# Unread identity matmuls added to TensorE's waits in a macaron transformer kernel

## The edit

Matmuls of the 128x128 identity with itself are added, each into columns of a PSUM bank whose contents nobody reads at that time. They carry no wait and signal nothing, so they run as soon as PE comes to them; PE comes to the wait behind them only when they are issued.

```diff
+            def stay_busy(bank, n):
+                for _ in range(n):
+                    nc.tensor.matmul(bank[:, 0:P], ident, ident, start=True, stop=True)
...
                                                 start=True, stop=True)
                 last.then_inc(bt_ps, 1)
+                stay_busy(S[1], 6)
                 for n in range(TPS):
                     pe.wait_ge(ln["h_ready"], n + 1)
                     last = nc.tensor.transpose(FB[:, P * n:P * (n + 1)], h[:, n, :], ident)
                 last.then_inc(zT_ps, 1)
+                stay_busy(S[1], 3)
                 pe.wait_ge(zT_ready, 1)
                 project(0)
...
+            FILL = {"xnT": 5, "gate": 2, "lin": 6, "out": 3}
             for part, k, g in program_order(T, "PE", not first):
                 l, t = divmod(g, T)
+                if first and g == 0 and part == "qkv" and k:
+                    stay_busy(O, 3)
+                if first and g == 0 and part == "rot":
+                    stay_busy(O, 2)
+                if first and g == T * DEPTH - 1 and part in FILL:
+                    stay_busy(O, FILL[part])
...
                 elif part == "xnT":
+                    if not first:
+                        stay_busy(O, 3)
                     pe.wait_ge(f_free, N_F * g + XNT)
                     nc.tensor.transpose(FB[:, 0:P], hs[:, g % 2, :], ident).then_inc(f_ps, 1)
```

## The program it belongs to

```python
def transformer(x):                       # DEPTH 6, 16 heads of 64, window 32
    for i in range(6):
        x = attn_layer(shift_tokens(x), Wqkv[i], q_scale[i], k_scale[i], Wo[i]) + x
        x = ffn_layer(shift_tokens(x), ln_g[i], ln_b[i], W1[i], b1[i], W2[i], b2[i]) + x
    return x
# attn_layer: q, k, v = x @ Wqkv; q and k l2-normed, scaled and rotated;
#   softmax(8 q k^T + window mask) v over this window of 32 and the one before; @ Wo
# ffn_layer: layernorm; hg = xn @ W1 + b1; (a * gelu(gate)) @ W2 + b2, inner width 341

x = x + 0.5 * transformer(layernorm(x))
x = x + alibi_attention(layernorm(x))     # 16 heads of 8 over all 512 tokens
x = x + 0.5 * transformer(layernorm(x))
```

## Baseline

| quantity | value |
|---|---|
| time, median of 3 runs | 905.56 us (904.96 to 909.76) |
| the profiled execution, its own time | 905.21 us |
| its span, slowest core (core 3) | 903.4 us |
| spans of the eight cores | 897.4 to 903.4 us |
| mean granted TensorE clock of a core | 0.965 to 0.974 |
| PE busy | 818.3 us, 91% |
| VectorE busy | 787.7 us, 87% |
| ScalarE busy | 795.2 us, 88% |
| GpSimd busy | 631.3 us, 70% |

### Its profile

How to read it: one execution, slowest core, us unless ns; L and a number is a source line. 1 busy time by engine, 2 the same in 40 slices (tenths; PEclk the granted TensorE clock), 3 DMA queues, 4 the chain that set the end, 5 groups by cost and what they waited for, 6 DMA issues and landing times.

```text
span 903.4 us, 28586 instructions; the slowest of 8 cores (897.4 to 903.4 us)
## 1 busy us (share of the span) xinstructions
PE 818.3 (91%) x9905; PEld 682.6 (76%) x9905; DVE 787.7 (87%) x2952; ACT 795.2 (88%) x2527; POOL 631.3 (70%) x701
## 2 busy tenths in 40 slices
PE   2799999999999999999778997989999989999985
PEld 1478888888888888887655675877777778777774
DVE  6999999999999999997439999898898998889972
ACT  2599999999999999999538788998999999989983
POOL 3888888888888888786246027777887777865650
PEclk9899999999999999999959999999999999999997
DMA  8522333323233234232041007124225242232110
GB/s 214 142 68 54 87 83 90 82 81 97 61 97 102 63 92 104 58 81 55 1 126 32 2 2 192 42 61 109 53 72 138 73 107 57 60 92 59 37 35 6
DMA packets 52969, 69.30 MB, mean 77 GB/s; under 512 B 17117, under 2 KB 37338, under 8 KB 52826
## 3 DMA queue, kind: packets, MB, share of 16 engines
q1 hardware_dynamic: 52826, 67.47, 29.1%
HBM read 35.79 MB, written 0.20 MB: 40 GB/s over the span
## 4 chain that ended last, share of the span: by engine, by line
PE 23%; ACT 13%; issue 6%; DVE 5%; POOL 2%; DMA 1%; SPq 0%; ACTq 0%; DVEq 0%; POOLq 0%
PE f_psQ L1220 4%; ACT f_pr L902 4%; PE f_psTA L1230 2%; PE f_psO L1267 2%; PE f_psS L1243 2%; PE f_psO L1278 2%; PE f_psTP L1254 2%; ACT f_prT L909 2%; ACT L943 1%; PE f_psF L1301 1%; ACT f_sq L875 1%; ACT f_gate L949 1%; PE f_psTP L1329 1%; PE f_psF L1345 1%; PE f_psS L1319 1%
## 5 line engine op out<-in xcount | busy, mean ns | idle before, releaser
L902 ACT ACTIVATE f_pr<-f_pr,f_mn 128x96 f32<-128x96 f32 x672 | 243.5, 367 | 3.5 <-DVE f_mn L1060 3.5
L783 POOL TENSOR_TENSOR f_qk<-f_qk,f_swap 128x512 f32<-128x512 f32 x168 | 214.4, 1280 | 42.7 <-DVE f_swap L1033 42.6
L793 POOL TENSOR_TENSOR f_pr<-f_pr,f_rden 128x384 f32<-128x384 f32 x168 | 135.7, 827 | 71.9 <-DVE f_rden L1066 71.9
L1060 DVE CUSTOM_DVE_ANT_0 f_pr<-f_psS,mask,f_norms 128x96 f32<-128x96 f32 x672 | 174.8, 309 | 1.2 <-PE f_psS L1243 0.9
L789 POOL TENSOR_TENSOR f_qk<-f_qk,f_norms 128x512 f32<-128x512 f32 x84 | 87.5, 1043 | 66.0 <-DVE f_norms L1053 65.9
L1220 PE MATMUL f_psQ<-w_high,f_xs_high 128*128 128x512 f32 x252 | 121.0, 480 | 12.6 <-DVE f_xs_high L1005 7.1
L902 ACT ACTIVATION_READ_ACCUMULATOR f_pr<-f_pr,f_mn 128x1 f32 x672 | 130.2, 194 | 0.0
L1029 DVE TENSOR_TENSOR f_qk<-f_psQ,f_tabs 128x512 f32<-128x512 f32 x168 | 113.3, 674 | 3.7 <-ACT f_sq L875 3.6
L1033 DVE TENSOR_TENSOR f_swap<-f_psQ,f_tabs 128x512 f32<-128x512 f32 x168 | 114.3, 681 | 0.0
L1042 DVE TENSOR_REDUCE f_ss<-f_sq 128x8 f32<-128x512 f32 x168 | 113.2, 677 | 0.0
L1254 PE MATMUL f_psTP<-eye,f_pr 128*96 128x128 f32 x672 | 104.1, 278 | 7.9 <-ACT f_prT L909 3.6
(11 more groups left out here) (172 smaller groups left out, 1832.6 us busy)
## 6 DMA issues: line engine op xcount, KB each, us to landing
f_v_half<-f_v SPq DMA_DIRECT2D x42, 384.0 KB, 5.0
f_v_half<-f_v SPq DMA_DIRECT2D x42, 256.0 KB, 3.7
f_wstage<-in_L_ffn_Wqkv SPq DMA_DIRECT2D x24, 384.0 KB, 5.3
f_wo<-in_L_ffn_Wo SPq DMA_DIRECT2D x12, 512.0 KB, 5.9
f_wstage<-in_L_ffn_Wqkv SPq DMA_DIRECT2D x12, 512.0 KB, 6.5
f_w<-in_L_ffn_W SPq DMA_DIRECT2D x12, 341.0 KB
f_v_half<-f_v SPq DMA_DIRECT2D x30, 128.0 KB, 2.5
f_qk<-in_L_ffn_Wqkv SPq DMA_DIRECT2D x6, 256.0 KB, 9.1
```

Of the source, the lines that this page charges most:

```text
L783: nc.gpsimd.tensor_tensor(chunk, chunk, swap[:, k % 2, :], ALU.add).then_inc(rot_ready, 1)
L793: nc.gpsimd.tensor_tensor(group, group, rden[:, 4 * k:4 * k + 4].unsqueeze(2).broadcast_to([P, 4, KEYS]), ALU.mult).then_inc(p_ready, 1)
L902: last = nc.scalar.activation(pr[:, hd, :], pr[:, hd, :], ACT.Exp, scale=-1.0, bias=mn[:, hd:hd + 1], accum_out=row_sum[:, hd:hd + 1])
L1060: last = nc.vector.tensor_tensor_reduce(pr[:, hd, :], S[e][:, k % SU * KEYS:(k % SU + 1) * KEYS], const["mask"][:, int(t == 0), :], norms[ ...
```

## Measured

Change in run time: -0.81%.

The changed kernel takes 899.9 us (median; 897.4 us lowest) against 908.49 us for the kernel before, measured beside it on the same chip. The ratio is 0.9919, with a 95% interval of 0.9895 to 0.9943: faster by 0.8%. Two of its ten executions (944.8 and 978.8 us) were disturbed ones in which one die ran slower; the ratio leaves them out.

A forecast was written before the change was run, and what follows sets the result against it. PE was taken as busiest or nearly so in the second stage (92 of 100 us), though not the only limit. Gains of 4.3 + 2.1 + 0.5 + 0.6 = 7.5 us gave 898 us, range 893 to 902.5.

The forecast's parts named there:

- Three fillers fit into the wait of 0.93 us and delay nothing: Second stage, before each tile's transpose: three fillers need about 0.45 us and fit PE's idle 0.93 us without delay.
- Two thirds of the missing 6.4 us come back, 4.3 us: Second stage, 600 to 870 us: 6.4 us of clock are missing; two thirds counted as gain, 4.3 us.
- The end of stage one wins 2.1 us: Last tile of stage one, alone and serial: gate, lin and out each win 0.72 us at held clock, 2.1 us.
- ALiBi's preparation wins 0.5 us: ALiBi's preparation: six fillers delay by up to 1.5 us, projections may return 1 to 2.5 us; 0.5 us gained.
- The first tile wins 0.6 us: First tile, taken as bound by VectorE and the loads: 0.6 us gained.
- The strongest way to be slower: Clock dips stay, 54 second-stage fillers cost 4 us after hiding, preparation loses 1.5 us: 911 us; chance of slower 0.06.

## Review

### Why the prediction was right, and where it was not

898 us was forecast and 899.9 us measured (898.2 us, if the ratio is put on the 905.56 us from which the forecast started). The direction, the range and the main cause held; one part of the sum failed, the preparation of ALiBi. In what follows a filler is one of the added identity matmuls, the first stage is the part with four tiles and the second the part with ALiBi and three tiles.

The main cause is TensorE's clock in the second stage. Before, the granted clock fell to half for a few microseconds now and then, and the tile in flight took 20.2 to 20.4 us instead of 18.8 to 19.0; this happened 17 times on the eight cores and never after the change. The 17 distances between the transposes of the normalised tiles shrank from 318.2 to 314.5 us on the mean of the cores, the largest part of the 6.8 us that the spans lost. With only the three fillers a tile of the second stage the kernel took 902.05 us against 907.99 us; with all the others and not these it was not run. In the two kernels profiled without fillers there, 17 and 12 of these distances were over 20 us; in the six with any there, none was.

The Trainium skill, "TensorE: Matmul & The Clock Gate", section "What's actually happening", says that the halved clock is the default state and that activity releases it. The trace agrees: the same three fillers at a place where TensorE did not wait also held the clock at 1.00 from 600 to 870 us, with the wait of 0.95 us left as it was. At the end of the stage, where fewer tiles are in flight, the place did matter: in the last of the 17 distances the clock fell on six of eight cores with the fillers in that place, and on none with them in the wait.

Point by point:

- **Three fillers fit into the wait of 0.93 us and delay nothing.** Right, though their size was wrong. I took 0.45 us for three from the four transposes of 0.60 us; a float32 identity matmul is run as two, and three took 0.83 us. They fitted with 0.28 us to spare. With six a tile, 1.50 us, each steady tile grew by 0.13 us and the kernel took 902.61 us.
- **Two thirds of the missing 6.4 us come back, 4.3 us.** It was 3.7 us on the mean core: 3.0 us from the 17 long tiles and 1.0 us from the last distance, less 0.3 us that the first distance grew (18.4 to 18.7 us). The 6.4 us had been read on the slowest core, which had four long tiles where the mean is two; its distances alone were 6.3 us above those of the changed kernel. The time follows the slowest core, so evening out the cores counts too.
- **The end of stage one wins 2.1 us, 0.72 us for each of three matmul groups.** 1.70 us on the mean core and 2.0 us on the slowest. All three groups run at full clock, but behind the first (gate) the gelu now waits for ScalarE's table load of 1.28 us, which the slow matmuls had covered: from gate to the next group (lin) 0.43 us were won and not 0.72. The six fillers ahead of lin took 1.50 us, not the 0.9 us forecast for a wait of 0.96 us; they delayed nothing because the later gelu left room for them (it ended at 452.11 us, and lin started at 452.16). With only the fillers of the last tile of this stage the stretch took 5.89 us on every core instead of 7.3 to 7.9, and the kernel 906.03 us.
- **ALiBi's preparation wins 0.5 us.** This step failed: the fillers' cost was put too low and the clock they bring was taken to last. The six fillers took 2.93 us, not 1.5, on every core, because each is run as two matmuls and the clock was at half there, and they stand before transposes that had not waited. From the bias matmuls to the first projection took 7.0 us instead of 5.4, and 4.9 us in the kernel that left out just the nine fillers, where the bias matmuls ran faster too, so ahead of the first projection the nine fillers cost 2.1 us; the next projections, at a better clock, gave 1.55 us back (8.01 to 6.46 us). Then the clock fell again in the stretch from 476 to 500 us, where VectorE is the busiest engine (21.8 to 22.2 of 24 us), on all eight cores (0.86 to 0.93) instead of five. Without the nine fillers the kernel took 899.23 us, no slower than with them; the way from the bias matmuls to the second stage's first transpose of a normalised tile was 0.8 us shorter (110.6 against 111.4 us). Over all kernels measured, that way is 111.3 us in the two with these fillers and 110.5 us in the six without. So they gained nothing that shows, and a cost of about 0.8 us is likely but not settled, since the kernels without them vary from 109.9 to 111.1 us.
- **The first tile wins 0.6 us.** 1.0 us: 25.0 us in all three kernels with its fillers, 25.6 to 26.4 us in the five without. The rest of stage one, up to its last transpose of a normalised tile, took 409.9 us with them and 411.0 us without (means), and the forecast had nothing for it. These 1.1 us lie in two places, and in both the time goes with the clock. The way from there to the stage's first such transpose took 23.9 to 24.0 us on the 13 cores without these fillers whose clock stayed at 1.00 between 40 and 50 us, 24.2 to 25.4 us on the 27 whose clock fell, and 24.1 to 24.2 us on all 24 cores with these fillers, whose clock stayed. The last distance between two such transposes took 13.2 us where the clock was 1.00 between 435 and 445 us and 14.2 to 15.6 us where it fell, which it did on 24 of the 40 cores without the first tile's fillers and on 5 of the 24 with them. From before to after the first place gave 0.56 us and the second 0.68 us. Why the clock fell less often in the second place stays open: with only the fillers at the end of the stage it fell there on six of eight cores, and the first tile's fillers were not run alone. Two windows of the kernel before, core 0, where it fell, and core 1, where it did not (busy time of PE, PEld, DVE, ACT, POOL, then granted clock, DMA share, GB/s):

```profile
435.00:445.00 10.00, 8.20 (x63) 6.88 (x63) 3.14 (x13) 6.88 (x17) 2.57 (x4) 0.66 0.01 2
435.00:445.00 10.00, 6.97 (x98) 5.66 (x97) 4.52 (x16) 7.29 (x18) 2.57 (x4) 1.00 0.01 2
```

The strongest way to be slower named two conditions: that the clock falls stay, and that the 54 fillers of the second stage cost time. Neither came. But the second is real where the place is wrong: with three fillers a tile ahead of matmuls that did not wait, and no other fillers, each tile took 0.63 us more and the kernel 915.42 us, 0.9% slower than before although the clock was 1.00 from 600 to 870 us.

### What to carry to other kernels

Where the granted clock of a steady stretch is a little under 1.00, as 0.97 here, look for single periods that are longer than their neighbours; their number times their excess (here 17 times about 1.4 us over eight cores) is an estimate of what filler matmuls can win. Put them right behind the last useful matmul ahead of a wait, and no more than fit, by their measured time; ahead of work that did not wait they cost more here than the clock gave back. Check on each core: the one with most long periods sets the time.

### What was not expected of the hardware

- The clock fell at 605 to 615 us of the kernel before on core 3 though no single idle time of PE there was longer than 1.2 us. Core 7 ran the same matmuls 0.9 us later with a wait of 1.17 us instead of 1.18, and its clock stayed at 1.00: its attention matmuls behind the wait took 1.15 us where those of core 3 took 1.83. So the wait alone does not tell whether the clock falls. Two windows of core 3 and one of core 7 (busy time of PE, PEld, DVE, ACT, POOL, then granted clock, DMA share, GB/s), and the row of core 7:

```profile
605.00:610.00 5.00, 3.56 (x40) 2.67 (x42) 4.86 (x22) 4.92 (x19) 3.40 (x4) 0.88 0.03 7
610.00:615.00 5.00, 5.00 (x37) 4.51 (x34) 2.99 (x9) 3.92 (x8) 4.90 (x7) 0.77 0.00 0
```

```profile
605.00:610.00 5.00, 3.42 (x31) 2.08 (x31) 4.86 (x23) 4.94 (x19) 4.28 (x5) 1.00 0.11 27
609.04 0.33 PE L1294 MATMUL f_psF<-eye,f_hs 128*128 128x128 f32 x1 [1.17 <-DVE f_hs L1086]
```

- The same program on eight cores had 0 to 4 such falls a core in the 17 distances of one execution, so the gain differs from core to core; one filler of 0.28 us a tile removed all of them in the steady part.
- The sixteen one-row bias matmuls take 1.94 us at a granted clock of 1.00 and 3.57 us at 0.50.
